# Dealing the side jobs of an attention batch evenly over its steps, in an attention plus mixture-of-experts kernel

### What does this kernel compute?

```python
x = x + attention(layernorm(x), ctx, mask, Wq, Wk, Wv, Wo)   # x: 8 x 512 x 256, 16 heads of 16
x = x + moe(layernorm(x), Wg, W1, b1, W2, b2)                # 8 experts, top 2, F = 1024, gelu
# attention: softmax(q @ k.T / 4) @ v for each head, then @ Wo.T
# moe: softmax gates, the best two experts of each token, capacity C = 2 * K * tokens / E,
#      ye = gelu(xe @ W1 + b1) @ W2 + b2, weighted sum of the two
```

### What does the change do?

It deals the jobs differently over the 16 steps (at most one in most halves of a step), so O0p goes from step 7 to step 5 and Q1n from step 3 to the end of step 4. Both halves of V are projected a batch ahead, into a second buffer of V. The transposed maxima leave psM in one copy of 128x512 to a new tile mx, and four small copies put them from there into Qs, one at a time in slots of their own. The weight splits, the statistics and the routing move to other steps, the load of the context comes ahead of the staging, and GpSimd's subtraction is made in four quarters, with its other work reordered.

```diff
-JOBS = [(["T0n"], ["T1n"]), (["Q0n"], ["K0n"]), (["R1"], []), (["K1n"], ["Q1n"]), (["N3p"], ["V1"]), (["M1p"], ["N0"]),
-        (["R2"], []), (["O0p"], ["O1p"]), ([], ["V0n"]), (["N1"], ["M0"]), (["R3"], []), (["U0p"], ["U1p"]), (["Lp"], []),
-        (["N2"], []), (["R0n"], []), (["Pp"], [])]
-AHEAD = ["T0n", "T1n", "Q0n", "K0n", "K1n", "Q1n", "V0n", "R0n"]
-NORM_SLOTS = [(4, 0), (4, 2), (5, 0), (5, 2)]
-H2_SLOTS = [(9, 2), (9, 3), (10, 0), (10, 1)]
-GATE_SLOTS = [(12, 3), (13, 2), (13, 3), (14, 0), (14, 1), (14, 2), (14, 3), (15, 0)]
-SPLITS = [(2, 1), (2, 3), (6, 0), (6, 2), (10, 1), (10, 3), (13, 1), (13, 3)]
+JOBS = [(["T0n"], ["T1n"]), (["N3p"], ["Q0n"]), (["R1"], ["K0n"]), (["M1p"], ["K1n"]), ([], ["Q1n"]), (["N0"], ["O0p"]),
+        (["R2"], ["O1p"]), ([], ["V0n"]), ([], ["U0p"]), (["U1p"], ["Lp"]), (["R3"], ["N1"]), (["M0"], ["V1n"]), ([], []),
+        ([], ["N2"]), (["R0n"], []), (["Pp"], [])]
+AHEAD = ["T0n", "T1n", "Q0n", "K0n", "K1n", "Q1n", "V0n", "V1n", "R0n"]
+NORM_SLOTS = [(2, 1), (2, 3), (3, 1), (3, 3)]
+H2_SLOTS = [(7, 2), (7, 3), (8, 0), (8, 1)]
+GATE_SLOTS = [(10, 1), (11, 1), (11, 3), (12, 1), (12, 3), (13, 1), (13, 3), (14, 3)]
+PUT_STEPS = [14, 2, 6, 10]
+PUT_SLOTS = [(0, 2), (0, 3), (1, 1), (1, 2)]
+SPLITS = [(4, 0), (4, 2), (7, 0), (7, 2), (11, 0), (11, 2), (13, 0), (13, 2)]
...
+        V = nc.alloc_sbuf_tensor_at("V", [P, 2, QT, NH, 2 * DH], F32, offset=place[0] - 2 * 4 * QT * NH * 2 * DH)
...
-        V = at("V", [P, QT, NH, 2 * DH])
...
+        mx = at("mx", [P, 2, T])
...
     (sync engine)
                     sp.wait_ge(job_rd, num("T1n") + 1)
                     sp.dma_start(xA[:, :, :], ROWS4((b + 2) % NB)).then_inc(xa_in, 16)
+                    if not isinstance(b, int) or b + 2 < NB:
+                        sp.wait_ge(ct_in, 16 * (b + 2))
+                        sp.sem_inc(sp_step, 1)
+                        load_context(b + 2, q)
...
-                sp.wait_ge(job_rd, num("V1") + 1)
-                if not isinstance(b, int) or b + 2 < NB:
-                    load_context(b + 2, q)
...
     (tensor engine)
-                    pe.wait_ge(job_rd, number(b, kind, f"R{g}") + 1 if g else put_before(b, kind))
+                    pe.wait_ge(mput, 4 * (NG * b + g + 1))
...
     (scalar engine)
+                elif what == "R":
+                    nb = b + 1 if name[-1] == "n" else b
+                    wait(act, mput, 4 * (NG * nb + i - 1))
+                    nc.scalar.copy(mx[:, i % 2, :], psM[:, :]).then_inc(job_rd, 1)
...
-            def put_max(b, kind, name, q, pl, n=None):
-                n = number(b, kind, name) if n is None else n
-                g = int(name[1])
-                if pl == 0:
-                    act.wait_ge(job_mm, n + 1)
-                for par in range(2):
-                    r, m = 64 * par + MAXR, 32 * (2 * par + pl)
-                    last = nc.scalar.copy(Qs[r:r + 2, 1 - q if name[-1] == "n" else q, 2 * g + pl, :].bitcast(F32R),
-                                          psM[m:m + 2, :])
-                if pl == 1:
-                    last.then_inc(job_rd, 1)
+            def put_max(b, g, k, q, ready):
+                par, pl = k // 2, k % 2
+                act.wait_ge(job_rd, ready)
+                r, m = 64 * par + MAXR, 32 * (2 * par + pl)
+                nc.scalar.copy(Qs[r:r + 2, q, 2 * g + pl, :].bitcast(F32R),
+                               mx[m:m + 2, g % 2, :]).then_inc(mput, 1)
...
-                        if hh in (1, 3):
-                            for name in amid:
-                                if name[0] == "R":
-                                    put_max(b, kind, name, q, hh // 2)
+                        for s in range(2):
+                            if (s, hh) in PUT_SLOTS and j - s in PUT_STEPS and (j - s != 14 or kind != LAST):
+                                g = PUT_STEPS.index(j - s)
+                                ready = number(b, kind, "R0n" if g == 0 else f"R{g}") + 1
+                                put_max(b + (1 if g == 0 else 0), g, PUT_SLOTS.index((s, hh)), 1 - q if g == 0 else q, ready)
...
-                        if (j, hh) == (13, 0) and kind != FIRST:
+                        if (j, hh) == (10, 3) and kind != FIRST:
                             gate(b)
...
     (vector engine)
-            v.memset(V[:, :, :, :], 1.0).then_inc(vset, 1)
+            v.memset(V[:, :, :, :, :], 1.0).then_inc(vset, 1)
...
     (GpSimd)
-                g.tensor_tensor(wsplit[:, c % 2, 1, :].bitcast(F32R), raw[:, c % 2, :], wsplit[:, c % 2, 0, :],
-                                ALU.subtract).then_inc(w_lo, 1)
+                for i in range(4):
+                    cols = slice(i * CHUNK // 4, (i + 1) * CHUNK // 4)
+                    last = g.tensor_tensor(wsplit[:, c % 2, 1, cols].bitcast(F32R), raw[:, c % 2, cols],
+                                           wsplit[:, c % 2, 0, cols], ALU.subtract)
+                last.then_inc(w_lo, 1)
...
-                split(b, 0, kind)
                 if kind != LAST:
                     first_norm(b + 3)
+                split(b, 0, kind)
+                if kind != FIRST:
+                    inverse_root(mv2, r2, ln2_stat, ln2_rs, b)
                 split(b, 1, kind)
                 if kind != FIRST:
-                    inverse_root(mv2, r2, ln2_stat, ln2_rs, b)
                     keep(b)
```

More of the change, by code:

```diff
@@ L90 @@
 PER = len(jobs_of(MID))
-def put_before(b, kind):
-    return number(b, kind, jobs_of(kind)[0]) - (0 if isinstance(b, int) and b < 2 else 1)
 def number(b, kind, name):
@@ L252, in build @@
         nm_done = sem("nm_done")
+        mput = sem("mput")
         smax_mm = sem("smax_mm")
@@ L416, in body @@
                     sp.dma_start(xR[:, :, :], ROWS4(b - 1)).then_inc(xr_in, 16)
-                sp.wait_ge(job_rd, num("V1") + 1)
-                if not isinstance(b, int) or b + 2 < NB:
-                    load_context(b + 2, q)
                 if kind == LAST:
+                    sp.wait_ge(job_rd, num("N3p"))
                     load_quarters((2,), (0, 1))
@@ L482, in scores_t, with values @@
                                  Qs[rows, q, 2 * g + hh // 2, :].bitcast(F32R), start=True, stop=True).then_inc(st_mm, 1)
-            def values(b, j):
+            def values(b, j, q):
                 g, kt = j // QT, j % QT
@@ L490, in values @@
                 for hh in range(G):
-                    last = nc.tensor.matmul(psO[32 * hh:32 * hh + 32, :], V[:, kt, g * G + hh, :],
+                    last = nc.tensor.matmul(psO[32 * hh:32 * hh + 32, :], V[:, q, kt, g * G + hh, :],
                                             probs[:, j % 2, hh, :], start=(kt == 0), stop=(kt == QT - 1))
@@ L497, in job @@
                 wait(pe, job_rd, n)
-                context = cT[:, 1 - q if name[-1] == "n" else q, :, :]
+                context = cT[:, 1 - q, :, :]
                 what = name[0]
@@ L589, in body @@
                     if j > 0:
-                        values(b, j - 1)
+                        values(b, j - 1, q)
                     elif kind != FIRST:
-                        values(b - 1, STEPS - 1)
+                        values(b - 1, STEPS - 1, 1 - q)
                     for name in amid:
@@ L603, in _ @@
             batches(pe, body)
-            values(NB - 1, STEPS - 1)
+            values(NB - 1, STEPS - 1, 1)
             for name in jobs_of(TAIL):
@@ L710, in out_copy, with job @@
                 nc.scalar.copy(oraw[:, g % 2, :], psO[:, :]).then_inc(o_copy, 1)
-            def job(b, kind, name, n=None):
+            def job(b, kind, name, q, n=None):
                 n = number(b, kind, name) if n is None else n
                 what = name[0]
-                if what not in "TQKVUM":
+                if what not in "TQKVUMR":
                     return
@@ L725, in job @@
                 elif what == "V":
-                    nc.scalar.copy(V[:, :, i * 8:(i + 1) * 8, 0:DH],
+                    nc.scalar.copy(V[:, 1 - q, :, i * 8:(i + 1) * 8, 0:DH],
                                    psM[:, :].rearrange("p (t h d) -> p t h d", t=QT, d=DH)).then_inc(job_rd, 1)
@@ L759, in _ @@
             act.wait_ge(vset, 2)
[L760 to L763, removed]
+            for n, name in enumerate(AHEAD):
+                job(-1, FIRST, name, 1, n)
+            for k in range(4):
+                put_max(0, 0, k, 0, len(AHEAD))
             def body(b, kind, q):
@@ L777, in body @@
                             for name in amid:
-                                job(b, kind, name)
-                        if hh in (1, 3):
-                            for name in amid:
-                                if name[0] == "R":
-                                    put_max(b, kind, name, q, hh // 2)
+                                job(b, kind, name, q)
+                        for s in range(2):
[3 more added lines that the diff above has]
```

(7 more changed lines are left out.)

### What does the profiler show before the change?

The page is one execution under the profiler, slowest core; times in us unless marked ns, Lnnn a source line. Parts: engine busy times, 40 slices in busy tenths (PEclk is TensorE's granted clock), DMA queues, the critical chain, the costliest instruction groups (busy, mean ns, idle before and its releaser), DMA issues.

```text
span 1379.4 us, 23899 instructions
## 1 busy us (share of the span) xinstructions
PE 1150.0 (83%) x6434; PEld 728.1 (53%) x6435; DVE 770.9 (56%) x1507; ACT 640.4 (46%) x1201; POOL 559.5 (41%) x630
## 2 busy tenths in 40 slices
PE   3288888888887888788888861599999999999996
PEld 1133334343343343343333431488888988888986
DVE  2355556566566566566566434255555555555654
ACT  2056566556556665655576620233333333333332
POOL 4113132432433343414324243355555555555553
PEclk9577788798797996976887965799999999999999
DMA  7565393483563853934926756125355344222220
GB/s 185 73 112 105 115 162 124 97 182 121 110 125 124 144 141 100 165 116 90 174 100 237 274 180 218 24 40 145 81 125 125 77 95 103 37 37 38 38 38 5
DMA packets 69274, 157.94 MB, mean 114 GB/s; under 512 B 12308, under 2 KB 30620, under 8 KB 66868
## 3 DMA queue, kind: packets, MB, share of 16 engines
q1 hardware_dynamic: 34020, 73.90, 27.1%
q0 software_dynamic: 33888, 77.94, 21.3%
q10 hardware_dynamic: 1296, 5.24, 1.0%
HBM read 79.98 MB, written 52.61 MB: 96 GB/s over the span
## 4 chain that ended last, share of the span: by engine, by line
PE 64%; DVE 11%; DMA 7%; ACT 6%; issue 5%; DVEq 3%; SPq 1%; POOL 1%; POOLq 0%; ACTq 0%
PE psMax L658 14%; PE psT L635 12%; PE psO L491 9%; PE psT L480 7%; PE psM L512 5%; DMA xR<-x 4%; PE psMax L646 4%; DVE negmax L849 3%; PE psM L542 2%; PE psMax L466 2%; ACT probs L702 2%; PE psM L518 2%; DMA out<-y,meta_in 1%; DMA Qs<-zrows 1%; PE psM L553 1%
## 5 line engine op out<-in xcount | busy, mean ns | idle before, releaser
L849 DVE TENSOR_REDUCE negmax<-psMax 128x2 f32<-128x1024 f32 x256 | 311.2, 1222 | 146.8 <-PE psMax L466 143.5
L702 ACT ACTIVATE probs<-psT 128x512 f32<-128x512 f32 x512 | 281.6, 599 | 132.6 <-PE psT L480 129.1
L480 PE MATMUL psT<-Qs,Ks 51*128 51x512 f32 x512 | 234.4, 530 | 65.3 <-ACT probs L702 63.5
L466 PE MATMUL psMax<-Ks,Qs 51*128 51x512 f32 x512 | 226.2, 540 | 23.7 <-DMA Qs<-zrows 19.8
L635 PE MATMUL psT<-Ws,XT 128*128 x852 | 229.9, 405 | 2.5 <-DVE XT L1129 1.3
L658 PE MATMUL psMax<-Ws,hT 128*128 x1704 | 218.2, 284 | 6.7 <-DVE hT L1141 6.4
L658 PEld LDWEIGHTS psMax<-Ws,hT 128*128 128x128 f32 x1704 | 205.3, 188 | 9.9 <-issue 9.9
L480 PEld LDWEIGHTS psT<-Qs,Ks 51*128 51x128 f32 x512 | 95.9, 216 | 186.5 <-ACT probs L702 122.6
L491 PE MATMUL psO<-probs,V 128*32 128x512 f32 x1024 | 182.0, 792 | 1.2 <-ACT probs L702 1.2
L816 ACT CAST hT<-psMax 128x512 fp32r<-128x512 f32 x142 | 76.4, 590 | 227.6 <-PE psMax L646 227.6
L635 PEld LDWEIGHTS psT<-Ws,XT 128*128 128x128 f32 x852 | 151.4, 190 | 29.4 <-issue 3.1
(11 more groups left out here) (161 smaller groups left out, 1322.0 us busy)
## 6 DMA issues: line engine op xcount, KB each, us to landing
wparts<-wsplit POOLq DMA_DIRECT2D x32, 1024.0 KB, 5.3
raw<-W POOLq DMA_DIRECT2D x32, 512.0 KB, 6.0
Ws<-wparts SPq DMA_DIRECT2D x16, 1024.0 KB
Ws<-wparts SPq DMA_DIRECT2D x32, 512.0 KB
Qs<-Qhi SPq DMA_DIRECT2D x32, 256.0 KB
Ks<-Khi SPq DMA_DIRECT2D x32, 256.0 KB
xA<-x SPq DMA_DIRECT2D x9, 512.0 KB, 3.6
cT<-ctxT SPq DMA_DIRECT2D x8, 512.0 KB, 15.3
```

Source lines behind the costliest of these rows:

```text
L466: last = nc.tensor.matmul(psMax[:, 2 * (qt % 2) + par, :], Qs[rows, q, pair, qt * P:(qt + 1) * P].bitcast(F32R), Ks[rows, q, pair, :].bitc ...
L480: nc.tensor.matmul(psT[:, hh % 2, :], Ks[rows, q, 2 * g + hh // 2, kt * P:(kt + 1) * P].bitcast(F32R), Qs[rows, q, 2 * g + hh // 2, :].bit ...
L702: nc.scalar.activation(probs[:, j % 2, hh, :], psT[:, hh % 2, :], ACT.Exp, scale=SCALE).then_inc(exp_rd, 1)
L849: v.tensor_reduce(both[:, :, QT * (pair % 2) + qt], psMax[:, 2 * (qt % 2):2 * (qt % 2) + 2, :], AX, ALU.max, negate=True).then_inc(max_rd, 1)
```

### What were the times without the change?

| | |
|---|---|
| median of 3 runs | 1383.91 us (1378.1 to 1386.07) |
| profiled execution, its own time | 1381.07 us |
| its span | 1379.4 us |
| TensorE busy | 1150.0 us (83%) |
| VectorE busy | 770.9 us (56%) |
| ScalarE busy | 640.4 us (46%) |
| GpSimd busy | 559.5 us (41%) |
| granted TensorE clock, mean of the span | 0.863 |

### What happened to the run time?

Slower: a run takes 2.6% more time than it did.

The changed kernel takes 1418.05 us (median of 4 runs, 1411.14 to 1424.64) against 1382.56 us for the kernel before (median of 4): a ratio of 1.026, 95% interval 1.020 to 1.032. It became slower by 2.6%, where a gain of 49 us was forecast.

The account below looks back on a forecast made before the run. No engine is full; TensorE stalls on the one psM bank and on psT waiting for ScalarE's exponentials, and loses clock after stalls. Sum: -48 - 16 - 25 + 4 + 36 = -49 us, to 1337 us, range 1300 to 1382.

Parts of the forecast that it names:

- 6 us of stall in each of six batches, 36 us: Load of xR behind the staging of Q1n, reader O0p two steps earlier: 6 us stall in six batches, 36 us added.
- the case named as the strongest against the forecast: xR keeps its 15.5 us median behind the staging, stalls six batches by 13 us, clock falling: 1395 us; chance of slower 0.14.
- a place behind the staging in line: The load of xR is issued behind the staging of Q1n, 7.3 to 18.1 us from issue to landing; 36 us added.
- 48 us for stalls around the transposes of the row maxima: At 32 transposes of maxima, copies delay the next exponential; moved splits and one copy from psM save 1.5 us each.
- 16 for jobs that stood two to a step: Jobs two to a step wait for each other's reader; dealing them apart saves 2 us a batch, 16 us.
- 25 for the clock: TensorE's matmuls run slower after a stall; fewer stalls regain clock, perhaps 25 us.
- 4 for the start: Ahead of the first batch, a longer memset and one more projection add about 4 us.

### Why was the prediction wrong?

**The main cause.** The changed kernel is slower because VectorE waits about 18 us for xR, the input rows that are added to the output projection, in each of six batches: 108.5 us in all. Issuing this one load ahead of the staging of Q and K (the copies that bring them into the layout of the score matmuls), with nothing else changed, took the changed kernel from 1418.05 to 1291.96 us. That is 126 us less, and 7% below the 1383 us of the kernel before. TensorE's direct idle time before the next job was 105.6 us, six waits of 17 to 18 us. Most of the rest fits the clock, which falls in the wait and is low after it: the second half of the output projection took 3.64 us, the first 1.99, and with the load moved TensorE was busy 13.3 us less for the same matmuls. A batch without the wait had a granted clock of 0.91 to 0.92, one with it 0.82 to 0.83.

**The step that failed: 6 us of stall in each of six batches, 36 us.** The mechanism was named rightly: the load sits behind the staging of Q1n, and its reader, the first half of the output projection (O0p), moves up. The size was a third of the truth. The estimate took for granted that much of the time to landing would still be hidden, and the 6 us were not worked out from the times at which the load and its reader would be ready. In the batch looked at, the load of the kernel before landed 38.0 us behind the first staging copy (360.77 to 398.8 us), and O0p was done on TensorE 37.6 us behind that copy, about half a microsecond sooner: there was nothing to spare. In the changed kernel O0p was done 18.7 us behind the first staging copy, 18.9 us sooner, while the load still landed 36.3 us behind it (358.08 to 394.4 us), 1.7 us sooner. The two steps by which the reader moved up, and what the steps before it gained in speed, were all turned into waiting, 17.6 us of it. The page before gave a sign of this: the load already held 4% of the span on the chain of work that ended last. Even the case named as the strongest against the forecast, 13 us in six batches and 1395 us, was too small. Putting the reader back to its old step, with the rest of the change kept, was not run.

**Queue or engines.** The forecast spoke of a place behind the staging in line. With the load on another queue, ScalarE's, issued at about the same point of the batch, the wait was still 72.8 us in six places, 17.8 us from issue to use in the batch looked at, and the kernel took 1384.95 us. So it is the DMA engines, more than the queue, that are taken: their share is 1.03 to 1.07 in the stretches of staging. The Trainium skill states in "DMA: Bandwidth & Descriptors", section "Issuing engines are not separate DMA queues", that loads issued by different engines run on the same 16 DMA engines and interleave. The trace agrees, with these 17.8 us against 18.7 on the shared queue. Why the staging moves only 130 GB/s with all engines full was not tried.

**The other terms: the sum came out, its parts did not.** The forecast took off 48 us for stalls around the transposes of the row maxima, 16 for jobs that stood two to a step, and 25 for the clock, and added 4 for the start: -85 us. The change apart from the load of xR is worth 86 us: 1378.22 us for the kernel before with the load moved, 1291.96 us for the changed one with the load moved. That they agree is luck. Between these two kernels TensorE's idle time fell by 42.4 us, not by the 64 that the two kinds of stall were to give, and its busy time by 42.2 us, not 25, for the same matmuls (mean granted clock 0.866 and 0.899). And the 48 us were given to the wrong thing. One copy of the maxima out of psM to mx and the new slots of the weight splits, put alone into the old order of jobs, made that kernel 19 us slower, and the copy without the new slots 31 us. ScalarE makes five copies there instead of four; TensorE's wait for the exponentials hardly falls (63.8 to 57.3 us), and 15.4 us of waiting for the last small copy come to it. Other waits shorten, so that its idle time grows by 4.0 us only. The other 26.6 of the 30.6 us by which the span grew are TensorE's busy time, for the same matmuls at a lower granted clock (0.846 instead of 0.866). What lowers the clock there stays open.

In the new order the same copy is worth 70 us: without it the kernel with the load moved took 1362.1 instead of 1291.96 us. It frees the bank psM early, and there a job stands right behind each of R1, R2 and R3, the transposes of the maxima, and otherwise waits up to 3.1 us (60.1 us in all). In the old order nothing followed them in their steps. The parts are worth something only together, and terms that are priced one by one from rows of the old order miss this. How the rest is shared among the even dealing, V a batch ahead and GpSimd's quarters was not tried.

The last sum is also off by 2 us: 49 us less than the 1383.91 us of before are 1335 us, and the forecast says 1337.

### What carries over to other kernels?

When a change moves the reader of a load forward, measure the landing from the start of the burst of transfers that the load shares the DMA engines with, and not only from its own issue; compare it with the time at which the reader's other input is ready; and issue a small load that is needed soon ahead of such a burst: here this was worth 126 us, while another queue was worth 33 us. A buffer that is given back earlier gains only where something stands behind it, so price it in the order of work in which it will be used: here one copy was worth 70 us in the new order and cost 31 us in the old. When a schedule as a whole gets slower, undo the one new wait first: here 86 us of gain lay hidden under it.

### What did the runs show of the hardware?

- All 16 DMA engines can be full at a low rate: in 18 us of staging in the changed kernel their share was 1.03 at 130 GB/s. A load of 512 KB issued into the staging took 17.8 us to its use even from a queue that held nothing else (14.2 to 22.5 us over six batches).
- The clock followed a wait of TensorE: granted 1.00 (2.4 GHz) while it was busy for 17.29 of 18 us, 0.68 in the next 14 us, 0.50 (1.2 GHz) in the last 5 us of the wait. The first work after it ran at the low level (0.50 from 396 to 400 us): the second half of the output projection took 3.64 us, the first half, ahead of the wait, 1.99 us.
- A kernel paced by waits can lose more by the clock than by the waits: with the maxima taken out of PSUM by five copies instead of four, in the old order of jobs, TensorE was idle 4.0 us longer and busy 26.6 us longer, for the same 6434 matmuls, at a mean granted clock of 0.846 instead of 0.866.
